# A four-layer network on one core: two siblings joined (last layer's delta attention in chunks of 32 and experts as one sequence; second layer's inverse with transposes by VectorE)

### What is the reference?

```python
# L1 attention: 8 heads of 128, per token
S = S * alpha_t[..., None, None]
kv = jnp.einsum('bhk,bhkv->bhv', k_t, S)
S = S + jnp.einsum('bhk,bhv->bhkv', k_t, (v_t - kv) * beta_t[..., None])
o_t = jnp.einsum('bhk,bhkv->bhv', q_t, S)
...
# L2 feed-forward: 8 experts, hidden width 256; all are computed and the sum is weighted (two weights per token are not 0)
h1 = jnp.einsum('th,eih->eti', x, w1)
h3 = jnp.einsum('th,eih->eti', x, w3)
act = jax.nn.silu(h1) * h3
y = jnp.einsum('eti,ehi->eth', act, w2)
out = jnp.einsum('eth,te->th', y, dense_w)
...
# L3 attention: 4 heads of 32, CHUNK = 32
T = -jnp.einsum('bhnid,bhnjd->bhnij', kbc, kc)
T = jnp.where(tri_strict, T, 0.0)
for i in range(1, c):
    T = T.at[..., i, :i].add(jnp.einsum('bhnj,bhnji->bhni', T[..., i, :], T[..., :, :i]))
T = T + jnp.eye(c, dtype=T.dtype)
u = jnp.einsum('bhnij,bhnjd->bhnid', T, vc)
w = jnp.einsum('bhnij,bhnjd->bhnid', T, kbc)
def step(S, inp):
    qi, ki, ui, wi = inp
    attn = jnp.where(mask_incl, jnp.einsum('bhid,bhjd->bhij', qi, ki), 0.0)
    u_i = ui - jnp.einsum('bhik,bhkd->bhid', wi, S)
    o_i = jnp.einsum('bhik,bhkd->bhid', qi, S) + jnp.einsum('bhij,bhjd->bhid', attn, u_i)
    S = S + jnp.einsum('bhci,bhcd->bhid', ki, u_i)
    return (S, o_i)
...
# its other paths: causal convolutions of 7 and 25 taps over v, then a router that mixes four paths
```

### What was edited?

Four things change.

- Second layer's attention: the matmul group that made `T` at each of four levels, and the one that turned level 0, are gone. VectorE makes `T` as a blockwise 32x32 transpose of `XTc`, and four copies put `XTc` into `XT` after the last level. The three decay sums per step (six matmul instructions and an Exp) are made once for all chunks ahead of the loop.
- Experts: the loop on the device becomes one sequence of 64 pairs of tile group and expert; the routing is done once for all 32 tiles ahead of it, `XNT` is read without a copy, `y` has three buffers in place of two, and the weighted sums are added to `X` directly.
- Last layer's paths: all four batches run ahead of the chunk steps. Keys and values are turned per head in 32x32 blocks; sums and scales stand inside the 25-tap convolution.
- Last layer's chunk steps: one pass for all four batches, chunks of 32 tokens. One step makes the 32x32 inverses of 128 tokens (16 per head: 4 chunks by 4 batches), and runs the four chunks of the 128 tokens before, with a 32x32 state per head and batch. All its matmuls but the output's turns are 32x32 (the scores 32x64), one for each head and chunk and batch.

```diff
+            sums = st.ps("sums", (P, 3, 4 * P))
             with nc.Block(no_gpsimd_drain=True) as block:
+                @block.tensor
+                def _(pe):
+                    for n, m in enumerate((c.upto, c.after, c.ones)):
+                        last = pe.matmul(sums[:, n, 0:TILES * H], m, flat(g_all[:]), start=True, stop=True)
+                    last.then_inc(s["sums_ps"], 1)
+
+                @block.scalar
+                def _(a):
+                    a.wait_ge(s["sums_ps"], 1)
+                    a.activation(decays[:].rearrange("p n t h -> p n (t h)"), sums[:, :, 0:TILES * H],
+                                 ACT.Exp).then_inc(s["decays_ready"], 1)
+                    a.wait_ge(s["decays_ready"], 1)
...
-                        blocks_of(bank[2], XTc, lambda p, b: Zt[p, b, :], s["t_ps"])
...
                 zt(6)
-                if j is not None:
-                    if r is not None:
-                        pe.wait_ge(s["s_used"], r + 1)
-                    if j >= 1:
-                        pe.wait_ge(s["decays_ready"], j)
-                    for n, m in enumerate((c.upto, c.after, c.ones)):
-                        last = pe.matmul(bank[6][:, 0, n * G:(n + 1) * G], m, of_chunk(g_all, j),
-                                         start=True, stop=True)
-                    last.then_inc(s["sums_ps"], 1)
...
                 def grow(n):
                     if q is None:
                         return
-                    v.wait_ge(s["T_ready"], LD * q + n)
-                    v.wait_ge(s["t_ps"], LT * q + n)
-                    v.tensor_tensor(T[:], bank[2][:, :, 0:32], T[:], ALU.add).then_inc(s["T_ready"], 1)
                     v.wait_ge(s["X_ready"], LD * q + n)
                     v.wait_ge(s["x_ps"], LX * q + n)
-                    if n < SMALL - 1:
-                        v.tensor_tensor(XTc[:], bank[4][:, :, 0:32], XTc[:], ALU.add).then_inc(s["X_ready"], 1)
-                    else:
-                        for k in range(4):
-                            last = v.tensor_tensor(XT[quarter(k), slot, :, quarter(k)], bank[4][quarter(k), :, 0:32],
-                                                   XTc[quarter(k)], ALU.add)
-                        last.then_inc(s["X_ready"], 1)
+                    v.tensor_tensor(XTc[:], bank[4][:, :, 0:32], XTc[:], ALU.add).then_inc(s["X_ready"], 1)
+                    v.wait_ge(s["X_ready"], LD * q + n + 1)
+                    v.transpose(flat(T[:]), flat(XTc[:])).then_inc(s["T_ready"], 1)
+
+                def place():
+                    for k in range(4):
+                        last = v.tensor_copy(XT[quarter(k), slot, :, quarter(k)], XTc[quarter(k)])
+                    last.then_inc(s["x4_ready"], 1)
...
-                                    spread(of_chunk(g_all, j), P),
+                                    spread(of_chunk(g_all[:], j), P),
                                     ALU.mult).then_inc(s["ga_ready"], 1)
                 if q is not None:
-                    v.wait_ge(s["zt_ps"], LZ * q + 1)
+                    v.wait_ge(s["lev0_ready"], q + 1)
+                    v.tensor_tensor(XTc[:], lev[:, 0], ident, ALU.add).then_inc(s["X_ready"], 1)
+                    v.wait_ge(s["X_ready"], LD * q + 1)
                     if q >= 1:
                         v.wait_ge(s["T64a_ready"], q)
-                    v.tensor_tensor(T[:], bank[1][:, :, 0:32], ident, ALU.add).then_inc(s["T_ready"], 1)
-                    v.wait_ge(s["lev0_ready"], q + 1)
-                    v.tensor_tensor(XTc[:], lev[:, 0], ident, ALU.add).then_inc(s["X_ready"], 1)
+                        v.wait_ge(s["zt_ps"], LZ * q)
+                    v.transpose(flat(T[:]), flat(XTc[:])).then_inc(s["T_ready"], 1)
                 if e is not None:
...
+            full = [P, TILES, EXPERTS]
+            NG = TILES // G
...
-            y = st.ps("y", (P, 2, G, P))
-            s = st.sems("xs_ready logits_ready shifted1 exps h1_ready h3_ready th_ready act_ready y_ready y_used "
-                        "added chain")
-            with nc.Fori(0, TILES // G) as i:
-                with nc.Block(no_gpsimd_drain=True) as block:
...
+            y = st.ps("y", (P, 3, G, P))
+            logits = st.ps("logits", full)
+            s = st.sems("logits_ready shifted1 exps h1_ready h3_ready th_ready act_ready y_ready y_used chain")
+            work = [(g, e) for g in range(NG) for e in range(EXPERTS)]
...
+                    def second_product(i):
+                        g, e = work[i]
+                        pe.wait_ge(s["act_ready"], 2 * i + 2)
+                        if i >= 3:
+                            pe.wait_ge(s["y_used"], i - 2)
+                        for j in range(G):
+                            for k in range(2):
+                                last = pe.matmul(y[:, i % 3, j, :], act[:, i % 2, k, j * P:(j + 1) * P], w2T[:, e, k, :],
+                                                 start=(k == 0), stop=(k == 1))
+                        last.then_inc(s["y_ready"], 1)
+
...
+                    for i, (g, e) in enumerate(work):
+                        xs = XNT[:, g * G * P:(g + 1) * G * P]
+                        for k in range(2):
+                            n = 2 * i + k
                             if n >= 2:
+                                pe.wait_ge(s["act_ready"], n - 1)
+                            pe.matmul(h1[:, n % 2, :], w1T[:, e, k * P:(k + 1) * P], xs, start=True,
+                                      stop=True).then_inc(s["h1_ready"], 1)
+                            pe.matmul(h3[:, n % 2, :], w3T[:, e, k * P:(k + 1) * P], xs, start=True,
+                                      stop=True).then_inc(s["h3_ready"], 1)
+                        if i >= 1:
+                            second_product(i - 1)
...
+                    def gather(i):
+                        g, e = work[i]
+                        v.wait_ge(s["y_ready"], i + 1)
+                        if i >= 1:
+                            v.wait_ge(s["y_used"], i)
...
-    for pair in range(2):
-        with Stage(nc, f"a3p{pair}") as st:
-            raw = st.sb("raw", [P, 3, TAPS - 1 + SEQ])
-            act = st.sb("act", [P, 3, SEQ])
-            th = st.sb("th", [P, SEQ])
-            vh = st.sb("vh", [P, MID - 1 + SEQ])
-            lm = st.sb("lm", [P, 2, SEQ])
-            for k in range(2):
-                with Stage(nc, f"a3p{pair}{k}") as inner:
-                    l3_paths_steps(nc, inner, XNT, c, 2 * pair + k, k, proj, wb, taps, wide_taps, raw, act, th, qk, vh, lm, S,
-                                   beta, nbeta, rnorms, kn_tok, outs)
-        with Stage(nc, f"a3d{pair}") as st:
-            l3_chunk_steps(nc, st, c, pair, small, qk, S, XT, T64, beta, nbeta, rnorms, kn_tok, outs)
-
-
-def l3_paths_steps(nc, st, XNT, c, b, k, proj, wb, taps, wide_taps, raw, act, th, qk, vh, lm, S, beta, nbeta, rnorms, kn_tok,
-                   outs):
+    with Stage(nc, "a3p") as st:
+        raw = st.sb("raw", [P, 3, TAPS - 1 + SEQ])
+        act = st.sb("act", [P, 3, SEQ])
+        vh = st.sb("vh", [P, MID - 1 + SEQ])
+        lm = st.sb("lm", [P, SEQ])
+        for b in range(BATCH):
+            with Stage(nc, f"a3p{b}") as inner:
+                l3_paths_steps(nc, inner, XNT, c, b, proj, wb, taps, wide_taps, raw, act, qk, vh, lm, bp, nbp, rnq, k_tok, outs)
+    with Stage(nc, "a3d") as st:
+        l3_chunk_steps(nc, st, c, small, within, qk, bp, nbp, rnq, k_tok, outs)
+
+
+def l3_paths_steps(nc, st, XNT, c, b, proj, wb, taps, wide_taps, raw, act, qk, vh, lm, bp, nbp, rnq, k_tok, outs):
 
 
     rawp = st.ps("rawp", (P, 3, SEQ))
     mid = st.ps("mid", (P, SEQ))
...
+            def turn_heads(out, src, sem):
+                for n in range(CHUNKS3):
+                    at = slice(n * CHUNK3, (n + 1) * CHUNK3)
+                    for h in range(HEADS3):
+                        last = pe.matmul(out[quarter(h), at], src[quarter(h), at], c.ident[quarter(h), quarter(h)], start=True,
+                                         stop=True)
+                last.then_inc(sem, 1)
...
+            convolve(act[:, 2, :], vh[:], wide_taps[:, LOCAL:], MID, {14: sums, 18: scales}).then_inc(s["path_ready"], 1)
...
+            def each(ms, out, lhs, rhs, first=None, end=None):
+                for m in ms:
+                    for h in range(H):
+                        p = quarter(h)
+                        last = pe.matmul(out(p, m), lhs(p, m), rhs(p, m), start=first in (None, m), stop=end in (None, m))
+                return last
...
+                    pe.wait_ge(s["lev_ready"], SMALL * q + n + 1)
+                    pe.wait_ge(s["T_ready"], LV * q + n)
+                    if n == 1 and r is not None and r >= 1:
+                        pe.wait_ge(s["o_ready"], r)
+                    each(every, whole(ztp), whole(lev[:, n]), whole(T)).then_inc(s["zt_ps"], 1)
...
+                    pe.wait_ge(s["zt_ready"], LV * q + n)
```

(132 more changed lines are left out.)

616 lines of the change are left out of this document (221 added, 395 removed).

### What does the profiler show before the change?

The page is one execution under the profiler, slowest core; times in us unless marked ns, Lnnn a source line. Parts: engine busy times, 40 slices in busy tenths (PEclk is TensorE's granted clock), DMA queues, the critical chain, the costliest instruction groups (busy, mean ns, idle before and its releaser), DMA issues. The chain is left out here.

```text
span 8867.9 us, 296237 instructions
## 1 busy us (share of the span) xinstructions
PE 7434.6 (84%) x129602; PEld 5365.8 (61%) x129602; DVE 5896.1 (66%) x11053; ACT 4141.6 (47%) x6986; POOL 2935.6 (33%) x2152
## 2 busy tenths in 40 slices
PE   7999699999996998988988998998986784756666
PEld 3443588888885665665665665666654453645534
DVE  6664477777776885876876866867865667253266
ACT  3554244444444775765765766756752121111121
POOL 0111022222223773764754755746730000101000
PEclk8998699999998998999999999999998895555556
DMA  0000000000001221221221222212210000000000
GB/s 14 1 1 1 5 5 5 5 5 5 5 3 40 70 73 43 69 72 40 73 65 47 70 59 56 71 50 63 72 30 5 9 0 2 3 2 2 4 0 12
DMA packets 192069, 256.75 MB, mean 29 GB/s; under 512 B 59957, under 2 KB 86452, under 8 KB 189876
## 3 DMA queue, kind: packets, MB, share of 16 engines
q1 hardware_dynamic: 190772, 237.70, 10.1%
HBM read 27.84 MB, written 2.10 MB: 3 GB/s over the span
## 5 line engine op out<-in xcount | busy, mean ns | idle before, releaser
L1764 PE MATMUL wa_front<-w_wqkv,wa_xsT 128*128 128x512 f32 x2000 | 994.8, 621 | 40.1 <-PEq L66 20.3
L1686 POOL TENSOR_TENSOR XNT<-XNT 128x1024 f32<-128x1024 f32 x396 | 937.8, 2368 | 251.2 <-DVE XNT L1870 251.2
L1689 POOL TENSOR_TENSOR XNT<-XNT,wa_rnorm 128x1024 f32<-128x1024 f32 x330 | 627.9, 1903 | 361.9 <-DVE wa_rnorm L1878 361.9
L1867 DVE TENSOR_TENSOR XNT<-wa_front,w_scaled 128x1024 f32<-128x1024 f32 x330 | 393.5, 1192 | 311.1 <-ACT wa_sq L1705 228.8
L1764 PEld LDWEIGHTS wa_front<-w_wqkv,wa_xsT 128*128 128x128 f32 x2000 | 346.3, 193 | 316.9 <-issue 297.4
L446 PE MATMUL a0h_ring<-a0h_QT,a0h_KT 32*128 32x512 f32 (+3 forms) x1536 | 457.5, 567 | 14.2 <-ACT a0h_E L564 10.4
L564 ACT ACTIVATE a0h_E<-a0h_ring 128x512 f32<-128x512 f32 (+1 forms) x640 | 320.6, 555 | 296.7 <-PE a0h_ring L446 295.1
L1705 ACT ACTIVATE wa_sq<-wa_front 128x1024 f32<-128x1024 f32 x335 | 340.1, 1015 | 182.5 <-PE wa_front L1764 182.5
L1870 DVE TENSOR_TENSOR XNT<-wa_front,w_scaled 128x512 f32<-128x512 f32 x660 | 421.0, 679 | 0.0
L1883 DVE TENSOR_REDUCE wa_norm<-wa_sq 128x16 f32<-128x1024 f32 x330 | 398.5, 1207 | 0.0
L1770 PEld LDWEIGHTS wa_front<-consts,XNT 128*128 128x128 f32 x2640 | 299.0, 142 | 124.7 <-issue 62.3
(11 more groups left out here) (659 smaller groups left out, 19547.7 us busy)
## 6 DMA issues: line engine op xcount, KB each, us to landing
wa_v_look<-wa_v_all SPq DMA_DIRECT2D x990, 128.0 KB, 2.4
wa_v_look<-wa_v_all SPq DMA_DIRECT2D x660, 64.0 KB, 2.0
wal_v_look<-wal_v_all SPq DMA_DIRECT2D x198, 128.0 KB, 2.4
wal_v_look<-wal_v_all SPq DMA_DIRECT2D x132, 64.0 KB, 2.0
w_wqkv<-in_L_ffn_Wqkv_dram SPq DMA_DIRECT2D x6, 1024.0 KB, 6.4
w_wo<-in_L_ffn_Wo_dram SPq DMA_DIRECT2D x6, 512.0 KB, 6.9
w_wqkv<-in_L_ffn_Wqkv_dram SPq DMA_DIRECT2D x12, 256.0 KB, 7.9
f2w_raw<-in_L_ffn_w_dram SPq DMA_DIRECT2D x48, 64.0 KB, 1.9
```

Of the source, the lines that this page charges most:

```text
L1686: g.tensor_tensor(rot[:, at], rot[:, at], part[:, at], ALU.add).then_inc(s[summed], 1)
L1689: g.tensor_tensor(rot[:, at], rot[:, at], spread(rnorm[:, at, :], HDW), ALU.mult).then_inc(s[done], 1)
L1764: last = pe.matmul(front[:, first + i, :], xsT[:, slot, :], wqkv[:, (2 * n + i) * 512:(2 * n + i + 1) * 512], start=True, stop=True)
L1867: v.tensor_tensor(rot[:, n], src, cos, ALU.mult)
```

### How fast was the old version?

| what | before |
|---|---|
| median of 3 runs | 8866.54 us |
| the profiled execution's own time | 8869.6 us |
| its span in the trace | 8867.9 us |
| mean granted TensorE clock | 0.873 |
| PE busy | 7434.6 us (84%) |
| DVE busy | 5896.1 us (66%) |
| ACT busy | 4141.6 us (47%) |
| POOL busy | 2935.6 us (33%) |

### Faster or slower?

New time over old: 0.9467, so faster.

| | before | after |
|---|---|---|
| median (4 runs each) | 8869.85 us (8864.33 to 8878.49) | 8398.35 us (8391.93 to 8401.22) |
| ratio, 95% interval | | 0.9467 (0.945 to 0.9483) |
| span in the trace | 8867.9 us | 8397.2 us |
| PE matmul instructions | 129,602 | 120,944 |

The kernel is 471 us faster; the forecast was 8381 us with a range of 8270 to 8500 us.

The account below looks back on a forecast made before the run. PE was taken to bound the second layer's attention, and instruction issue to pace the new chunk steps. Gains of 135 (attention) + 50 (experts) + 286 (chunk steps) + 15 (paths) = 486 us gave 8381 us, range 8270 to 8500.

Parts of the forecast that it names:

- the chunk steps: Last layer's chunk steps: one new stage of 418 us in place of 704, so 286 us gained.
- the experts: Experts' stage of 434 us: eight starts and ends of an iteration become one, with longer routing ahead; 50 us gained.
- the second layer's attention: Second layer's attention: at most 254 us removed, some waits come back, so 135 us counted as gain.
- how fast PE gets its instructions: Last layer's chunk steps: PE stops for issue about every 128 small matmuls, stops 3.74 us apart, 29 ns an instruction.
- The step that was too small: Last layer's new chunk steps: about 14,400 PE instructions at 29 ns each give 418 us.
- the decay sums' 53.5 us: Second layer's attention: removing the decay sums' matmuls counts 53.5 us within the at most 254 us.
- The removed matmuls: Second layer's attention: matmuls that made T 116.9 us, turn of level 0 29.1 us, decay sums 53.5 us.
- which waits come back: Second layer's attention: VectorE's addition then transpose stand in every level's chain, so some waits return; 135 us gain counted.
- The transpose itself: Second layer's attention: VectorE's transpose was taken to last as long as the addition it replaces.
- The paths: Last layer's paths, ahead of the chunk steps: 15 us gained.
- The way to a slower kernel: Second and last layers: transposes at four times an addition, chunk steps at 43 ns an instruction; 8938 us, slower 0.03.

### Why was the prediction right in its sum, and wrong in several of its steps?

The forecast was 8381 us and the kernel took 8398.35 us. That it came within 17 us is luck in part, since errors of its terms cancelled. Against the forecast gain of 486 us, the chunk steps brought 26 us less, the experts 20 more and the second layer's attention 5.5 more, and the unchanged stages took 15.5 us longer.

**The main cause of the gain** is the last layer's chunk steps: 715.4 us became 455.4 us, 260 of the 471 us. With this layer's attention put back alone (paths and chunk steps), the kernel took 8657.41 us, and the two together took 1016.6 us in place of 744.0. Two passes over 8 chunks of 128 tokens, 355.8 and 359.6 us, with 8147 PE instructions in the first, became one pass for all four batches with 14,368.

The number of instructions fell by only an eighth. What went is the time of each, 44 ns on average before and 32 after, and with it the larger matmuls. In the first pass before, nine groups larger than 32x32 sum to 137 us of PE's time for 851 instructions, and to 139 us in the second. These are two of them:

```profile
L2753 PE MATMUL a3d_rec<-a3d_R,a3x_XT 128*128 128x32 f32 x128 | 29.0, 402 | 4.7 <-DVE a3d_R L2863 4.7
...
L2768 PE MATMUL a3d_rec<-a3d_u,a3d_AT 128*128 128x32 f32 x120 | 26.3, 384 | 0.0
```

In the new stage all larger groups together sum to 37 us (28.4 for the scores, 8.9 for the output's turns). The difference, 239 us, is nearly all of the 260. This is read from the two traces; no run took the sizes of the matmuls apart.

What sets the new stage, mainly, is how fast PE gets its instructions. The forecast took this from two stops in the trace before, 3.74 us and 128 instructions apart, 29 ns each. A stage of 4096 such instructions with no wait at all took 115.3 us, 28 ns each, though PE was busy only 61.87 us of it. With 1792 instructions less that no chain waits for, the stage took 409.4 us, against 442.6 to 455.4 in four kernels that hold them all.

**The step that was too small**: the forecast gave the new stage 418 us, its number of instructions times that pace and nothing else. It took 455.4, and 442.6 to 451.1 in three other kernels with the same code. (The old passes it took as 704 us for both, twice the window of the first; they were 715.4.) The pace alone gives 112 blocks of 3.74 us, 419 us. The missing part is mostly the start of each step: no level of the new inverse can begin before the scores, the masks by GpSimd, the first addition and the transpose have followed each other, and PE has little else to do. In the kernel after, this is the timeline of one such start:

```profile
7670.81 3.30 PE L2668 MATMUL a3d_gq<-a3x_qk 32*32 32x64 f32 x128
...
7674.19 0.69 DVE L2839 TENSOR_TENSOR a3d_N<-a3d_gq,a3d_sb 128x512 f32<-128x512 f32 x1 [2.58 <-PE a3d_gq L2668]
...
7674.96 6.60 POOL L2784 TENSOR_TENSOR a3d_lev<-a3d_N,a3x_small 128x512 f32<-128x512 f32 x5 [48.65 <-DVE a3d_N L2839]
...
7676.25 1.73 DVE L2845 TENSOR_TENSOR a3d_XT<-a3d_lev,a3x_small 128x512 f32<-128x512 f32 x1 [0.58 <-POOL a3d_lev L2784]
...
7678.02 0.71 DVE L2801 STREAM_TRANSPOSE a3d_T<-a3d_XT 128x512 f32<-128x512 f32 x1
...
7678.83 2.06 PE L2668 MATMUL a3d_ztp<-a3d_T,a3d_lev 32*32 32x32 f32 x128 [4.13 <-issue]
```

PE stood for 4.13 us and began 0.10 us after the transpose had ended. The profile calls this wait "issue" too, but here the time of the transpose's end tells the real releaser. From the stop before it to this one 10.6 us passed for 241 instructions, where the pace alone takes 7.0; eight such starts at 3.6 us are 29 us, which brings 419 to 448. Counted the same way, the eight starts of this trace cost 2.9 to 5.1 us each, 30 in all; the first step, which has no chunks to run beside its inverse, lost another 7. These sums were only worked out from the trace, and no run took the start apart. They hang on the pace too: the stops of the stage without waits were 3.6 us apart on average, and 112 blocks at that pace are 403 us.

**The second layer's attention** was forecast at 135 us and gained 140.5 (1742.4 to 1601.9 us), but two steps of it failed. It counted 254 us at most, the decay sums' 53.5 us among them, and took 135 of them with no working, so the near hit is luck in part. With only the inverse put back, the sums still ahead of the loop, the stage took 1743.1 us: the sums had stood where PE else waits for ScalarE's copy of `Zt`, and that wait grew from 0.8 to 31.6 us without them. The removed matmuls were counted too high as well: their rows sum to 199.5 us, while PE's busy time fell by 151.6 (1621.4 to 1469.9 us). The other failed step is which waits come back. The forecast expected them at every level of the inverse, where VectorE now has an addition and then a transpose. There PE waited 6.9 us for `T`, 0.5 before. The waits that came stand behind the levels, 31.4 us for the last copy of `Zt` and 17.5 us for the four copies into `XT`. As counted, the 54.4 us for GpSimd's first level are gone:

```profile
L1097 PE MATMUL a1s_bank<-a_XT,a1s_Zt 64*64 64x64 f32 x512 | 43.2, 224 | 31.4 <-ACT a1s_Zt L1241 31.4
...
L1087 PE MATMUL a1s_bank<-a1s_Zt,a_XT 32*32 32x32 f32 x512 | 26.0, 190 | 17.7 <-DVE a_XT L1391 17.5 <-ACT a1s_Zt L1239 0.2
```

The transpose itself is as cheap as was assumed, 311 ns against 287 for the addition it replaced:

```profile
L1387 DVE STREAM_TRANSPOSE a1s_T<-a1s_XTc x256: 311/311/315, 1068.6 to 2583.9; 128x128 f32<-128x128 f32 x128
```

The Trainium skill ("VectorE: DVE Perf Modes", "The three transpose paths") gives 311 ns for 128x128 in bfloat16 and says that the blocks of 32x32 are turned each by itself, which is just what this kernel's layout needs; the trace shows the same 311 ns in float32.

**The experts** were forecast at 50 us and gained 70.2. With the loop put back alone the stage took 436.2 us in place of 366.2, and the kernel 8446.31 us. The size was off, not the mechanism. In the loop before, PE waited 40.7 us for the copy of the tiles, in eight iterations, and 20.6 us for VectorE, which has the routing ahead of the first activations: 61.3 us, of which 13.9 are left. That is 47 us, close to the 50. The part not counted is PE's own time, which fell by 23 us, from 375.3 to 352.6, for the same 1602 matmuls, with the granted clock at 0.92 in the loop and 0.96 in the sequence.

**The paths** were forecast at 15 us and gained 14.6.

**The way to a slower kernel**, transposes at four times an addition and the new chunk steps at 43 ns an instruction, did not come about: a transpose takes 311 ns against the addition's 287, and the chunk steps 455.4 us for 14,368 instructions, 32 ns each.

**What stays open**: the unchanged stages between took 15.5 us more than before (4092.9 to 4108.4 us). In the six other kernels run, all with most of the change in them, they took 4103.9 to 4118.9 us, with any one part undone too, and the stretch ahead of every change took 1039.8 to 1063.0 us with the same code. So the loss is of the size of the spread from run to run, but all seven traces lie above the one of before; no run tells these apart.

### What carries over to other kernels?

Cost a long straight run of small matmuls by its number of instructions, not by what each computes: here 3.5 to 4.0 us for 128, at the lower clock, though PE's own work was 1.93 us. No run shows this at the higher clock. Before counting removed matmuls as a gain, look at what PE does behind them; if the next one waits for another engine's copy, the removed work turns into that wait. Where the profile says "issue", compare the start with the ends of what the instruction needs: a regular distance and a fixed number of instructions is the pace of the instructions, a start just behind another engine's end is a wait.

### What did the runs show of the hardware?

PE gets its instructions in blocks of 256, each of them one DMA packet of 16 KB (967 packets, 15.84 MB in the main instruction queue of the page after). The stage of 4096 small matmuls and as many weight loads had 32 such packets, and leaving 1792 matmuls and their weight loads out of the chunk steps took 14 away (113 to 99). In the stage without waits one packet lay between any two stops: it began 1.05 to 1.98 us after PE had started again, and PE stopped until 1.24 to 1.57 us after the packet had ended. This is the order of an engine that stands until its next block is there. That the packet is what PE waits for is inferred from it; no run changed the packets alone. The Trainium skill ("Runtime: NRT & Kernel Launch", "Instruction fetch mechanics") says that instructions are refilled in blocks of 16 KiB, 256 instructions, and the count agrees. It also says that the cost of crossing a block is mostly hidden: for these matmuls it was not, with 53 us of stops in a stage of 115.3 us.

A VectorE instruction with both operands in SBUF takes longer when GpSimd is at work in the same time. The multiplication that makes `y` shows both cases in one trace: 692 ns in the two of 64 steps in which GpSimd does nothing beside it, and a median of 1537, where it starts 0.06 us behind a multiplication of GpSimd and ends 0.55 us behind its end.

```profile
L1471 DVE TENSOR_TENSOR a1s_y<-a1s_y,a1s_rstd x64: 692/1537/1543, 1108.5 to 2602.1; 128x512 f32<-128x512 f32 x64
```

Where it starts decides its length. The addition that starts the inverse took 582 ns in the kernel before (median of 64) and 1345 after, on the same 128x128, and GpSimd was at work beside it in both:

```profile
L1423 DVE TENSOR_TENSOR a1s_XTc<-a1s_lev,a_small x64: 574/582/1028, 1062.2 to 2713.6; 128x128 f32<-128x128 f32 x64
```
```profile
L1411 DVE TENSOR_TENSOR a1s_XTc<-a1s_lev,a_small x64: 1336/1345/1351, 1063.0 to 2570.8; 128x128 f32<-128x128 f32 x64
```

In both kernels it ended 0.15 us behind the end of GpSimd's multiplication of 1.27 us. Before, it started 0.83 us into that multiplication, and after, 0.07 us into it. In the chunk steps the addition of two SBUF operands on 128x512 took 1733 ns beside GpSimd, where the one that reads PSUM took 692.
